# Two graph layers over an 8192 by 8192 matrix: five blocks kept in their buffers across the layers, rows refitted

### What is the reference?

```python
# layer 0: x is 8192 x 128
msg = x @ W + B
sens = exp(-(1.0 / adj - 1.0) ** 2 / (2.0 * 0.5 * 0.5))
x = layernorm(x + where(adj < 1.0, sens, 0.0) @ msg)
# layer 1
h = proj(mobius_matvec(weight, x))
h = proj(mobius_add(h, proj(expmap0(bias))))
x_tangent = logmap0(h)
support_t = adj @ x_tangent
h = proj(expmap0(support_t))
h = proj(expmap0(relu(logmap0(h))))
out = layernorm(x + h)
```

### Which lines change?

Row 15 becomes the first of the late rows. Its blocks 11 to 15, the last blocks of the first layer, are no longer taken early; they stay in the `pair` buffers that they were loaded into for the first layer until the late products have used them, so that they are not loaded again. `late_places` gives every other late block the next buffer that comes free. Nine rows in place of seven have one fp32 product at position 4, the order of the rows is another, and three landing slots move.

```diff
--- before.py
+++ after.py
@@ -28,6 +28,7 @@
 
 SLOT, PRODUCT, LIFT, LAG, ROW_LAG = 5.55, 3.43, 1.8, 4.5, 5
 FLUSH, TAN_SLOT = 2, 13
+KEEP = 11
 
 
 QUICK = (1,)
@@ -45,6 +46,11 @@
 def behind(i):
 
     return 1 if i >= 2 else 0
+
+
+def kept(i, b):
+
+    return i == NB - 1 and b >= KEEP
 
 
 def early_jobs():
@@ -62,14 +68,14 @@
         if now + PRODUCT - (n + 1) * SLOT > (ROW_LAG if b >= NB - 2 else LAG):
             continue
         ready = i - 1 if b < tan_slot(i) + behind(i) else i
-        if b < ready and b not in done[i]:
+        if b < ready and b not in done[i] and not kept(i, b):
             jobs[n] = (None, i, b)
             done[i].add(b)
             now += PRODUCT
             continue
 
         def left(r):
-            return [c for c in range(ready) if c not in done[r] and (r != i or c < b)]
+            return [c for c in range(ready) if c not in done[r] and (r != i or c < b) and not kept(r, c)]
 
         if current is not None:
             r, where, taken = groups[current]
@@ -104,8 +110,10 @@
 LOADED = [n for n, (g, _, _) in JOBS.items() if g is not None]
 
 
-ROWS = (14, 1, 2, 3, 10, 15, 5, 11, 13, 9, 7, 6, 12, 0, 4, 8)
-LATE = [(i, b) for i, r in enumerate(ROWS) for b in range(NB) if (r, b) not in EARLY]
+ROWS = (15, 1, 2, 3, 5, 7, 0, 4, 9, 11, 14, 6, 12, 13, 10, 8)
+
+LATE = [(i, b) for i, r in enumerate(ROWS)
+        for b in sorted(range(NB), key=lambda c: i == 0 and (c == NB - 1, not kept(r, c))) if (r, b) not in EARLY]
 
 
 def accumulator(g):
@@ -137,14 +145,38 @@
 NS = 3
 HALVES = (slice(0, T // 2), slice(T // 2, T))
 
-WHOLE_ROWS = (1, 3, 5, 7, 11, 12, 14)
+WHOLE_ROWS = (1, 3, 5, 6, 7, 11, 12, 14, 15)
 WHOLE = (4,)
 SPLIT = [m for m, (r, b) in enumerate(LATE) if r > 0 and not (r in WHOLE_ROWS and late_row(r).index(b) in WHOLE)]
 ROW_ENDS = [max(m for m, (q, _) in enumerate(LATE) if q == r) for r in range(NB)]
 
 
-LAND_VECTOR = (4, 8, 9, 13, 14, 16, 17, 18, 19, 21)
-LAND_SCALAR = (9, 13, 15, 21, 25)
+
+KEPT = {m: (NB * NB - NB + b) % NA for m, (r, b) in enumerate(LATE) if r == 0 and kept(ROWS[r], b)}
+
+
+def late_places():
+
+
+    free = [(n % NA, ("first", min(n + 2, NB * NB))) for n in range(NB * NB - NA, NB * NB) if n % NA not in KEPT.values()]
+    counts = [len(range(k, NB * NB, NA)) for k in range(NA)]
+    place, loads = {}, []
+    for m in range(len(LATE)):
+        if m in KEPT:
+            place[m] = KEPT[m]
+        else:
+            place[m], freed = free.pop(0)
+            counts[place[m]] += 1
+            loads.append((m, counts[place[m]], freed))
+        free.append((place[m], ("late", m)))
+    return place, loads
+
+
+LATE_PLACE, LATE_LOADS = late_places()
+LATE_COUNT = {m: count * 16 for m, count, _ in LATE_LOADS}
+
+LAND_VECTOR = (4, 8, 9, 13, 14, 16, 17, 18, 21, 21)
+LAND_SCALAR = (9, 13, 14, 20, 25)
 
 
 LAND_APART = 14
@@ -318,10 +350,6 @@
 
             return (half_done, j + 1) if half == 0 else late_count(SPLIT[j])
 
-        def late_loaded(m):
-
-            return ((NB * NB + m) // NA + 1) * 16
-
         def due(slot, after):
 
             return [(r, k) for r in range(NB) for k, n in enumerate(after) if LAND_FROM[r] + n == slot]
@@ -368,13 +396,14 @@
                 if n >= NA:
                     freed(n)
                 load(n // NB, n % NB)
-            for m, (r, b) in enumerate(LATE):
-                if m < NA:
-                    sp.wait_ge(l0_done, min(NB * NB + m - NA + 2, NB * NB))
+            for m, _, (freed_by, value) in LATE_LOADS:
+                if freed_by == "first":
+                    sp.wait_ge(l0_done, value)
                 else:
-                    sem_, value = late_count(m - NA)
-                    sp.wait_ge(sem_, value)
-                sp.dma_start(pair[(NB * NB + m) % NA][:, :, :], adj[ROWS[r], b]).then_inc(adj_loaded[(NB * NB + m) % NA], 16)
+                    sp.wait_ge(*late_count(value))
+                r, b = LATE[m]
+                k = LATE_PLACE[m]
+                sp.dma_start(pair[k][:, :, :], adj[ROWS[r], b]).then_inc(adj_loaded[k], 16)
             for half in HALVES:
                 sp.wait_ge(last_ready, half.stop)
                 sp.dma_start(out_blocks[ROWS[NB - 1]][:, half, :], row[:, half, :]).then_inc(last_stored, 16)
@@ -534,10 +563,10 @@
             def split(m, u):
 
                 j = SPLIT.index(m)
-                act.wait_ge(adj_loaded[(NB * NB + m) % NA], late_loaded(m))
+                act.wait_ge(adj_loaded[LATE_PLACE[m]], LATE_COUNT[m])
                 if j >= NS:
                     act.wait_ge(*half_count(j - NS, u))
-                nc.scalar.activation(pair_hi[j % NS][:, HALVES[u], :], pair[(NB * NB + m) % NA][:, HALVES[u], :],
+                nc.scalar.activation(pair_hi[j % NS][:, HALVES[u], :], pair[LATE_PLACE[m]][:, HALVES[u], :],
                                      ACT.Copy).then_inc(hi_ready, 1)
 
 
@@ -834,7 +863,7 @@
 
                 j = SPLIT.index(m)
                 dve.wait_ge(hi_ready, 2 * j + u + 1)
-                v.tensor_tensor(pair_lo[j % NS][:, HALVES[u], :], pair[(NB * NB + m) % NA][:, HALVES[u], :],
+                v.tensor_tensor(pair_lo[j % NS][:, HALVES[u], :], pair[LATE_PLACE[m]][:, HALVES[u], :],
                                 pair_hi[j % NS][:, HALVES[u], :].bitcast(f32), ALU.subtract).then_inc(lo_ready, 1)
 
             def last_lift():
@@ -1040,11 +1069,12 @@
                         if t == T // 2 - 1:
                             last.then_inc(half_done, 1)
                 else:
-                    pe.wait_ge(adj_loaded[(NB * NB + m) % NA], late_loaded(m))
-                    if r == 0:
+                    if m not in KEPT:
+                        pe.wait_ge(adj_loaded[LATE_PLACE[m]], LATE_COUNT[m])
+                    if m < SPLIT[0]:
                         pe.wait_ge(tan_ready, b + 1)
                     for t in range(T):
-                        last = mm(acc, tan[:, b, t, :], pair[(NB * NB + m) % NA][:, t, :],
+                        last = mm(acc, tan[:, b, t, :], pair[LATE_PLACE[m]][:, t, :],
                                   start=(b == row[0] and t == 0), stop=(b == row[-1] and t == T - 1))
                 last.then_inc(late_count(m)[0], 1)
```

### Where does the old version spend its time?

The page is one execution under the profiler, slowest core; times in us unless marked ns, Lnnn a source line. Parts: engine busy times, 40 slices in busy tenths (PEclk is TensorE's granted clock), DMA queues, the critical chain, the costliest instruction groups (busy, mean ns, idle before and its releaser), DMA issues.

```text
span 1830.0 us, 14875 instructions
## 1 busy us (share of the span) xinstructions
PE 1749.8 (96%) x4925; PEld 903.2 (49%) x4925; DVE 1698.3 (93%) x2143; ACT 1707.6 (93%) x1437; POOL 79.2 (4%) x130
## 2 busy tenths in 40 slices
PE   6878999998999999999999999999999999999997
PEld 3423434343444444444443444444444467778775
DVE  7999999989999999999999899899999699999998
ACT  8999999999999999999999999999999568888885
POOL 0000000000000000000000000000000000000000
PEclk9999999999999999999999999999999999999998
DMA  8557877878786878686766677767566599999994
GB/s 337 187 212 273 327 270 291 294 276 290 267 321 256 301 258 315 226 321 238 290 216 257 218 287 253 290 214 290 201 253 218 196 362 406 412 397 415 399 393 189
DMA packets 80541, 522.33 MB, mean 285 GB/s; under 512 B 9616, under 2 KB 10768, under 8 KB 21072
## 3 DMA queue, kind: packets, MB, share of 16 engines
q1 hardware_dynamic: 68400, 488.34, 69.8%
q0 software_dynamic: 12064, 33.04, 6.3%
HBM read 500.63 MB, written 20.71 MB: 285 GB/s over the span
## 4 chain that ended last, share of the span: by engine, by line
PE 61%; DVE 23%; ACT 10%; issue 4%; DMA 1%; SPq 0%; DVEq 0%; ACTq 0%
PE acc L955 32%; PE acc L995 11%; PE acc L982 7%; DVE pair_lo L837 7%; DVE wt L666 5%; ACT wt L456 5%; DVE wt L660 4%; ACT wt L462 3%; PE acc L1037 3%; PE acc L1039 3%; PE acc L1038 3%; ACT wt L450 2%; DMA pair<-in_adj 1%; PE acc L1047 1%; PE mx_ps L965 1%
## 5 line engine op out<-in xcount | busy, mean ns | idle before, releaser
L955 PE MATMUL acc<-wt,msg 128*128 128x512 f32 x2048 | 923.8, 599 | 54.5 <-DVE wt L666 54.3
L660 DVE SCALAR_TENSOR_TENSOR wt<-pair,wt 128x2048 f32<-128x2048 f32 x256 | 585.5, 2287 | 84.6 <-ACT wt L456 84.1
L955 PEld LDWEIGHTS acc<-wt,msg 128*128 128x128 f32 x2048 | 387.5, 192 | 552.1 <-issue 478.4
L666 DVE SCALAR_TENSOR_TENSOR wt<-pair,wt 128x2048 f32<-128x2048 f32 x256 | 584.4, 2283 | 0.0
L450 ACT ACTIVATE wt<-pair 128x2048 f32<-128x2048 f32 x256 | 485.4, 1896 | 19.9 <-DMA pair<-in_adj 19.3
L462 ACT ACTIVATE wt<-wt 128x2048 f32<-128x2048 f32 x256 | 485.0, 1895 | 2.7 <-DVE wt L660 2.7
L456 ACT ACTIVATE wt<-wt 128x2048 f32<-128x2048 f32 x256 | 485.0, 1894 | 0.0
L995 PE MATMUL acc<-other,tan 128*128 128x512 f32 x648 | 291.3, 592 | 0.0
L837 DVE TENSOR_TENSOR pair_lo<-pair,pair_hi 128x1024 fp32r<-128x1024 f32 x220 | 259.9, 1216 | 0.0
L540 ACT ACTIVATE pair_hi<-pair 128x1024 fp32r<-128x1024 f32 x220 | 223.7, 1051 | 26.4 <-PE acc L1039 24.0
L995 PEld LDWEIGHTS acc<-other,tan 128*128 128x128 f32 x648 | 122.9, 190 | 153.5 <-issue 153.5
(11 more groups left out here) (143 smaller groups left out, 641.2 us busy)
## 6 DMA issues: line engine op xcount, KB each, us to landing
pair<-in_adj SPq DMA_DIRECT2D x380, 1024.0 KB, 5.5
other<-in_adj SPq DMA_DIRECT2D x81, 1024.0 KB, 7.2
early_sums<-part POOLq DMA_DIRECT2D x47, 256.0 KB, 5.5
x_in<-in_x_cols POOLq DMA_DIRECT2D x16, 256.0 KB, 3.8
x_rows<-row POOLq DMA_DIRECT2D x16, 256.0 KB, 5.6
x_in<-x_rows POOLq DMA_DIRECT2D x16, 256.0 KB, 6.4
part<-early_sums POOLq DMA_DIRECT2D x16, 256.0 KB, 7.8
out_y<-row POOLq DMA_DIRECT2D x15, 256.0 KB, 6.4
```

Source lines behind the costliest of these rows:

```text
L660: v.scalar_tensor_tensor(buf, pair[n % NA][:, :, :], 0.5, buf, ALU.subtract, ALU.mult).then_inc(z_ready, 1)
L666: v.scalar_tensor_tensor(buf, pair[n % NA][:, :, :], 1.0, buf, ALU.is_lt, ALU.mult).then_inc(w_ready, 1)
L955: last = mm(acc0[odd][:, :], msg[:, b, t, :], wt[(i * NB + b) % NX][:, t, :], start=(b == 0 and t == 0), stop=(b == NB - 1 and t == T - 1))
```

### What were the times without the change?

| | |
|---|---|
| median of 3 runs | 1829.73 us (1829.61 to 1835.15) |
| profiled execution | 1831.78 us, span 1830.0 us |
| PE, DVE, ACT busy | 96%, 93%, 93% |
| chain that ended last | PE 61%, DVE 23%, ACT 10% |
| loads of `adj` into `pair` / `other` | 380 / 81, 1 MB each |
| early products on `pair` (L982) / on `other` (L995) | 408 / 648 records |
| late products in fp32 (L1047) | 112 records |
| late products split (L1037, one of three kinds) | 440 matmuls |
| VectorE's half of a split (L837) | 220, mean 1216 ns |

### What happened to the run time?

Run time stayed within half a per cent, up by 0.38%.

The changed kernel is slower. It took 1837.69 us (median of 20 runs, 1832.82 to 1839.9), and the kernel before, timed beside it, 1830.58 us (20 runs, 1826.51 to 1835.15). The ratio is 1.0038, 95% interval 1.0030 to 1.0045: about 7 us more. The profiled execution has a span of 1837.9 us against 1830.0.

What follows compares the result with a forecast made beforehand. The prediction took TensorE to bound the late stage. Whole products (-1.4 to +2.8 us), a closed 1.0 us tangent wait, order and slots (about 1 us either way) and almost nothing from loads left 1830 us, range 1825 to 1836.

Steps and rivals of the forecast that it cites:

- TensorE sets the time: Late stage, second half: TensorE busy for all but 0.4 of 180 us, so fewer splits relieve VectorE and give little.
- about 1 us either way: Late stage: predicted effect of the new order of rows and the moved landing slots together, faster or slower.
- five loads less take away almost no wait: Late stage: splits wait only 1.9 us for block loads between 1500 and 1800 us, so dropping 5 MB gains almost nothing.
- The count of products: Late products: 14 + u whole against 14 before, at 0.69 us each, u of 1 to 4: -1.4 to +2.8 us.
- the two ways that were left open: Early schedule from step 251: three products of row 15 are replaced by loaded blocks of other rows, or dropped.
- The wait for the last tangents: First late row: a 1.0 us wait, which more whole products, covering 1462 to 1479 us before, would close.
- The way to slower that it named: First late row: only three 3.43 us products cover 17 us, TensorE idles 7 us, time 1837 us; slower overall had 0.15.

### Why the forecast of no change was wrong

The main cause of the 7 us: the new order of rows. It puts the landings closer together in the first half of the late stage, and there VectorE, not TensorE, sets the pace. With the old order put back alone, the ratio to the kernel before fell from 1.0038 to 1.0013, 4.6 of 7 us; the stretch between the first and the last landing's sum went from 337.2 to 333.2 us, with 331.3 us before the change. That edit also made one more late product an fp32 one, which was not run apart.

**The mechanism.** Four halves of a block take VectorE 4.53 us, so one takes 1.13 us. What is left of VectorE's work between the first and the last landing is 5.4 us for each landing. TensorE takes 2.74 us for a split product, 3.43 us for an fp32 one and 0.44 us for the transposes of a landing. Two landings are at least 14 half-block slots apart, and a product has two slots. In such a stretch without an fp32 product VectorE needs 14 × 1.13 + 5.4 = 21.2 us and TensorE 7 × 2.74 + 0.44 = 19.6 us; with one, VectorE splits 12 halves and needs 19.0 us, and TensorE 6 × 2.74 + 3.43 + 0.44 = 20.3 us. So the order of rows, which says how many products and how many fp32 ones stand between two landings, decides which engine waits. These are means: the steps of a landing are spread over the slots behind it, and single distances vary around them.

The rows behind the first have 2, 8, 10, 9, 4, 5, 10, 10 late products in the new order and had 5, 8, 10, 9, 5, 9, 9, 8. The ninth landing stands 116 slots behind the first, stood 126 behind it before, and 124 with the old order put back. From the first landing's sum to the ninth's, in us (VectorE's work is the stretch less the time it stood still, TensorE's is the sum by these prices for 59, 55 and 58 split products, 4, 3 and 4 fp32 ones and 8 landings):

| kernel | halves | VectorE's work | TensorE's sum | measured |
|---|---|---|---|---|
| before | 118 | 176.5 | 178.9 | 178.6 |
| changed | 110 | 167.9 | 164.5 | 170.6 |
| old order put back alone | 116 | 174.8 | 176.2 | 179.4 |

Only in the changed kernel of these three is VectorE's work the larger. There the stretch is 6.1 us longer than TensorE's sum, and 3.2 us with the old order put back. From the ninth landing on TensorE has more to do in all three, and takes 152.7, 166.5 and 153.7 us for sums of 153.1, 164.8 and 153.8 us. VectorE has time over there (it waits 4.6 us for TensorE at the last landing of the changed kernel), but waiting that has happened is not given back. The weight loads' waits for VectorE in the changed kernel, first up to the ninth landing's sum, then from there on; below them the same with the old order put back alone:

```profile
PEld turned L1084 <- DVE o_t L886: 5.3, 6, 1.5
PEld acc L1066 <- DVE pair_lo L866: 3.8, 6, 1.0
...
PEld turned L1084 <- DVE o_t L886: 4.5, 5, 1.5
PEld acc L1066 <- DVE pair_lo L866: 2.7, 5, 1.0
```

```profile
PEld turned L1084 <- DVE o_t L886: 3.2, 4, 1.5
PEld acc L1066 <- DVE pair_lo L866: 2.4, 4, 1.0
...
PEld turned L1084 <- DVE o_t L886: 2.9, 4, 1.2
PEld acc L1066 <- DVE pair_lo L866: 1.0, 1, 1.0
```

One part of the packing is not the order's. The first two landing sums, before and changed:

```profile
1485.59 0.68 DVE L857 TENSOR_TENSOR o_t<-acc,part 128x512 f32<-128x512 f32 x1
1504.20 0.66 DVE L857 TENSOR_TENSOR o_t<-acc,part 128x512 f32<-128x512 f32 x1
```

```profile
1487.62 0.69 DVE L886 TENSOR_TENSOR o_t<-acc,part 128x512 f32<-128x512 f32 x1 [2.78 <-DMA part<-early_sums]
1508.51 0.66 DVE L886 TENSOR_TENSOR o_t<-acc,part 128x512 f32<-128x512 f32 x1
```

The distance grew from 18.6 to 20.9 us, since the second row has two late products and none of them whole, where it had five with one whole. Row 1 is the second row in either order; it lost three late products because the early schedule took three of its blocks in place of the three of row 15 that are kept. The distance is 20.9 us in every run with the old order too. By itself it costs little: TensorE's transposes of these two landings stood 20.8 us apart in the changed kernel, where VectorE had started late, but 19.5 us, without a wait, with order, reloading and slots put back.

The record of a half lasted 1216 ns, before and after. The Trainium skill, "VectorE: DVE Perf Modes", section "The TRN2 errata — SBUF-src ops pay a fixed extra latency per instruction", gives (N + 151) / 0.96 ns for an fp32 tensor_tensor add of N elements, by which 1024 elements are estimated at 1224 ns. The trace agrees within 1%, for a subtraction with fp32r output. What a half costs VectorE in a row of them is the 1.13 us from start to start, not its record.

**The forecast said that TensorE sets the time, so that relief or load of VectorE gives little.** This step failed. It was read from waits of nearly zero in the kernel before. They showed that TensorE lost nothing there, not that VectorE had room: it was 99% busy in the same stretches. The two engines were in balance (176.5 against 178.9 us up to the ninth landing), and the balance did not hold for the new order. The "about 1 us either way" for the new order and the landing slots together was the term that was mis-sized: between the first and the last landing the order was worth 4.0 us (put back alone) and 3.5 us (put back with the blocks loaded again), and the slots 1.2 us (alone) and 1.8 us (on top of order and reloading).

**The forecast said that five loads less take away almost no wait.** Right as far as it went: no run shows a gain from them. What the forecast left out is when the other loads run. The kept blocks hold five of seven buffers, the DMA engines stand still at the end of the first layer (share 0.05 from 1440 to 1460 us, 0.51 before), and the loads then run while the last row is stored. That store was waited for 8.6 us in place of 4.8, the first landing's sums came late, and VectorE stood still for 2.8 us. With the blocks loaded again the wait was gone and the first landing came 2.5 us sooner; with the blocks kept, two other profiles had no such wait and one had 2.0 us. It is a part of the loss in some executions; in the times it is not resolved, for the reloading gave 1.0024 by itself (interval 1.0012 to 1.0036) and nothing on top of the old order (1.0016 and 1.0013). The Trainium skill, "DMA: Bandwidth & Descriptors", section "Issuing engines are not separate DMA queues", says that transfers issued by different engines run on the same 16 DMA engines and interleave. The trace fits with that: the store was issued by GpSimd and the loads by SyncE, and the store was waited for 8.6 us when the loads ran behind it and 5.7 us when they were loaded as before. In two other profiles with kept blocks it was 7.7 and 6.4 us, so the size varies; that the loads slow the store was not measured apart from the rest.

**The count of products.** The three early products of row 15 were replaced by three loaded ones, one of the two ways that were left open, and the first late row has eight whole products. The forecast then had 17 whole late products; there are 15, since two of the nine rows are too short for a product at position 4. By TensorE's prices that is 0.7 us more, not 2.1. The wait for the last tangents went, as forecast: behind the lift TensorE did seven whole products without a stop.

**The way to slower that it named.** It gave 1837 us, near to what was measured, by TensorE idling 7 us for the last tangents. That did not happen. The agreement is by chance.

**What accounts for the loss.** In the profiles the late stage grew by 8.8 us: 5.9 between the first and the last landing and 2.9 ahead of the first. Order, reloading and slots put back together give 7.7 of it. TensorE's own sum says the same: it waited about 0.9 us between its first split product and the last landing before, and 10.6 us now.

**Left open.** With all three put back the ratio is 1.0013, interval 1.0001 to 1.0024. The late stage is 1.1 us longer than before there, about half of the 2.4 us; it has two fp32 products more, 1.4 us of TensorE's work by its prices, which would cover it but was not run apart. The rest is not explained. The order is worth less in the times when the blocks are loaded again: the ratio went from 1.0024 to 1.0016 only, with overlapping intervals, where the profiles give 3.5 us. Nor are the sums of work the whole account up to the ninth landing: giving the two short rows an fp32 product took 4.5 us of work from VectorE there and gave TensorE 1.4 us, and this stretch shrank from 170.6 to 169.7 us only (ratio 1.0022), 3.8 us above TensorE's sum. The stretch behind the ninth landing stayed at 166.5 us. Moving the landings apart in the new order was not tried.

### What carries over to other kernels?

A wait of zero does not show that the other engine has room: when two engines are both over 98% busy, work out for each stretch what either needs, for an order of work can turn the limit with nearly the same amount. Before keeping a buffer to save a load, look at what the freed load slots were doing at that moment; here, with five loads less, the DMA engines stood still at the end of the first layer (share 0.05), and in two of the four profiles with kept blocks VectorE then waited 2.0 and 2.8 us for the sums. And where a rule picks "the fifth product of a row", count the rows that have one.

### What did the runs show of the hardware?

The time at which the first late product started, behind the same or nearly the same first layer, varied from 1453.8 to 1459.5 us over the profiles (both ends with the blocks loaded again, which differ in the order of late rows alone), while the 13.1 to 13.2 us behind the last landing's sum and single gaps between landings (20.9 us from the first landing's sum to the second's, in the changed kernel and five of the six experiments) hardly moved. Effects of 1 to 3 us in the late stage so show in parts of one profile and only weakly in medians of 11 runs.
